# Output product of graph attention in a four-layer stack: fp16 high and low parts in place of fp32

### Which function is being tuned?

```python
def _L0_gnn_ref(x, adj, Wq, Wk, Wv, Wo):       # x is the layer-normed input
    q = heads(x @ Wq)
    k = heads(x @ Wk)
    v = heads(x @ Wv)
    scores = jnp.einsum('bhnd,bhmd->bhnm', q, k) / sqrt_dk
    mask = adj.astype(bool)[:, None]
    scores = jnp.where(mask, scores, -jnp.inf)
    attn = jax.nn.softmax(scores, axis=-1)
    out = jnp.einsum('bhnm,bhmd->bhnd', attn, v)
    out = out.transpose(0, 2, 1, 3).reshape(b, n, d)
    return jax.nn.relu(out) @ Wo
...
x = x + _L0_gnn_ref(_layernorm(x, axis=-1), adj, L0_gnn_Wq, L0_gnn_Wk, L0_gnn_Wv, L0_gnn_Wo)
x = x + _L0_ffn_ref(_layernorm(x, axis=-1), L0_ffn_gate_w, L0_ffn_experts)
x = x + _L1_gnn_ref(adj, _layernorm(x, axis=-1), L1_gnn_W1, L1_gnn_att_src1, L1_gnn_att_dst1, L1_gnn_b1, L1_gnn_W2, L1_gnn_att_src2, L1_gnn_att_dst2, L1_gnn_b2)
x = x + _L1_ffn_ref(_layernorm(x, axis=-1), L1_ffn_expert_weights, L1_ffn_expert_biases, L1_ffn_mixer_w, L1_ffn_mixer_b)
```

### What was edited?

ScalarE's fp32 copy of the turned rows oT becomes a scaled write of their fp16 high part; VectorE writes the fp16 low part from the same PSUM bank, behind the frame's first row maxima; and the product with Wo becomes three fp16 terms (high x high, high x low, low x high) of two chunks each, for each of the two row tiles. Wo is split once at the start. The output's scale in the residual addition follows. The helpers low_part and split_product exist already.

```diff
--- before.py
+++ after.py
@@ -124,6 +124,7 @@
         wo_sb = sb("wo_sb", [P, KD, D])
         gw_sb = sb("gw_sb", [P, KD, NE])
         gw_hi, gw_lo = (sb(s, [P, KD, NE], F16) for s in ("gw_hi", "gw_lo"))
+        wo_hi, wo_lo = (sb(s, [P, KD, D], F16) for s in ("wo_hi", "wo_lo"))
         w1_hi, w1_lo = (sb(s, [P, KD, H1 * F1], F16) for s in ("w1_hi", "w1_lo"))
         watt_hi, watt_lo = (sb(s, [P, KD, 2 * H1], F16) for s in ("watt_hi", "watt_lo"))
         w2_sb = sb("w2_sb", [P, KF, D + 2])
@@ -183,7 +184,7 @@
         probsT_hi = pair("probsT_hi", [P, 4, NT, P], F16)
         probsT_lo = pair("probsT_lo", [P, 4, NT, P], F16)
         o_sb = pair("o_sb", [P, NT, D])
-        oT = pair("oT", [P, KD, N])
+        oT_hi, oT_lo = (pair(s, [P, KD, N], F16) for s in ("oT_hi", "oT_lo"))
         x1 = pair("x1", [P, NT, D])
         stage.close()
 
@@ -292,10 +293,10 @@
 
         (mask_ready, z_ready, z_turned, zT_ready, zT_lo_ready, var_ready, rstd_ready, z2_ready, z2_turned, z2T_ready,
          z2T_lo_ready, var2_ready, rstd2_ready, qk_made, q_kept, v_made, v_hi_kept, v_lo_kept, o_made, o_ready,
-         o_turned, oT_ready, y_made, x1_ready, gates_made, gates_kept) = (event(s, 2) for s in (
+         o_turned, oT_hi_ready, oT_ready, y_made, x1_ready, gates_made, gates_kept) = (event(s, 2) for s in (
             "mask_ready", "z_ready", "z_turned", "zT_ready", "zT_lo_ready", "var_ready", "rstd_ready", "z2_ready",
             "z2_turned", "z2T_ready", "z2T_lo_ready", "var2_ready", "rstd2_ready", "qk_made", "q_kept", "v_made",
-            "v_hi_kept", "v_lo_kept", "o_made", "o_ready", "o_turned", "oT_ready", "y_made", "x1_ready", "gates_made",
+            "v_hi_kept", "v_lo_kept", "o_made", "o_ready", "o_turned", "oT_hi_ready", "oT_ready", "y_made", "x1_ready", "gates_made",
             "gates_kept"))
         scores_made, max_ready, exp_done = (event(s, 8) for s in ("scores_made", "max_ready", "exp_done"))
         turn_made, turn_kept_v, turn_kept_a = (event(s, 16) for s in ("turn_made", "turn_kept_v", "turn_kept_a"))
@@ -660,7 +661,8 @@
                     unit_exps(3)
                 if has(-1):
                     act.wait_ge(o_turned.sem, o_turned.now(p, q + 1))
-                    nc.scalar.copy(oT[q][:, :, :], work2(q)).then_inc(oT_ready.sem, 1)
+                    nc.scalar.activation(oT_hi[q][:, :, :], work2(q), ACT.Copy, scale=1 / PROB_SPLIT)\
+                        .then_inc(oT_hi_ready.sem, 1)
                 if has(0):
                     keep_probs(i, g, 2)
 
@@ -877,8 +879,9 @@
                 if has(-2):
                     pe.wait_ge(oT_ready.sem, oT_ready.now(i - 1, g + 1))
                     for t in range(NT):
-                        ins = product(work2(g)[:, t, :], lambda c: oT[g][:, c, t * P:t * P + P],
-                                      lambda c: wo_sb[:, c, :], KD)
+                        ins = split_product(work2(g)[:, t, :],
+                                            lambda a, c: (oT_hi, oT_lo)[a][g][:, c, t * P:t * P + P],
+                                            lambda b, c: (wo_hi, wo_lo)[b][:, c, :])
                     ins.then_inc(y_made.sem, 1)
                 if has(-1):
                     values(p, q, 1)
@@ -898,7 +901,7 @@
                 if has(1):
                     if not has(0):
                         pe.wait_ge(weights_in, 5 * 16)
-                        pe.wait_ge(setup_step, 8)
+                        pe.wait_ge(setup_step, 10)
                     pe.wait_ge(zT_lo_ready.sem, zT_lo_ready.now(j, h + 1))
                     for w, at in (((wq_hi, wq_lo), 0), ((wk_hi, wk_lo), KD)):
                         for m in range(KD):
@@ -1178,7 +1181,7 @@
             nc.vector.memset(eb_sb[:, :], 0.0).then_inc(zeros_ready, 1)
             nc.vector.memset(minus_one[:, :], -1.0).then_inc(zeros_ready, 1)
             v.wait_ge(zeros_ready, 4)
-            SETUP_STEPS = 8
+            SETUP_STEPS = 10
 
             class Links:
 
@@ -1214,7 +1217,8 @@
             def split_weights():
                 v.wait_ge(weights_in, 5 * 16)
                 for n, (full, hi, lo) in enumerate(((wq_sb, wq_hi, wq_lo), (wk_sb, wk_hi, wk_lo),
-                                                    (wv_sb, wv_hi, wv_lo), (gw_sb, gw_hi, gw_lo))):
+                                                    (wv_sb, wv_hi, wv_lo), (gw_sb, gw_hi, gw_lo),
+                                                    (wo_sb, wo_hi, wo_lo))):
                     nc.vector.tensor_scalar(hi[:, :, :], full[:, :, :], SPLIT, None, ALU.mult).then_inc(setup_step, 1)
                     v.wait_ge(setup_step, 2 * n + 1)
                     low_part(lo[:, :, :], full[:, :, :], hi[:, :, :], SPLIT).then_inc(setup_step, 1)
@@ -1253,6 +1257,10 @@
 
                 if has(0):
                     row_max1(0)
+                if has(-2):
+                    v.wait_ge(oT_hi_ready.sem, oT_hi_ready.now(i - 1, g + 1))
+                    low_part(oT_lo[g][:, :, :], work2(g), oT_hi[g][:, :, :], 1 / PROB_SPLIT)\
+                        .then_inc(oT_ready.sem, 1)
                 if has(-1):
                     probs_low(p, q, 2)
                 if has(1):
@@ -1268,7 +1276,7 @@
                     v.wait_ge(xk_loaded[g].sem, xk_loaded[g].now(i - 1))
                     v.wait_ge(y_made.sem, y_made.now(i - 1, g + 1))
                     v.wait_ge(x1_stored[g].sem, x1_stored[g].before(i - 1))
-                    nc.vector.scalar_tensor_tensor(out=x1[g][:, :, :], in0=work2(g), scalar=1 / (SPLIT * PROB_SPLIT),
+                    nc.vector.scalar_tensor_tensor(out=x1[g][:, :, :], in0=work2(g), scalar=1 / SPLIT ** 2,
                                                    in1=x_keep[g][:, :, :], op0=ALU.mult, op1=ALU.add)\
                         .then_inc(x1_ready.sem, 1)
                 if has(1):
```

### What did one profiled run look like?

The page is one execution under the profiler, slowest core; times in us unless marked ns, Lnnn a source line. Parts: engine busy times, 40 slices in busy tenths (PEclk is TensorE's granted clock), DMA queues, the critical chain, the costliest instruction groups (busy, mean ns, idle before and its releaser), DMA issues.

```text
span 1920.9 us, 40676 instructions
## 1 busy us (share of the span) xinstructions
PE 1615.0 (84%) x13504; PEld 1189.9 (62%) x13504; DVE 1450.3 (75%) x4436; ACT 1058.2 (55%) x3028; POOL 420.6 (22%) x312
## 2 busy tenths in 40 slices
PE   4999999999999610578899899889889989988997
PEld 3788888888888500366566556656556655665663
DVE  3899989999989588347866866776786686677666
ACT  2787877777878310245545544554554554455450
POOL 1111111111111010421322232232132223123210
PEclk8999999999999655689999999999999999999998
DMA  2212122212121130110110110111011011011000
GB/s 72 66 62 76 60 70 67 73 64 73 63 69 48 51 123 10 66 33 7 39 44 5 44 38 5 44 38 32 17 38 44 5 44 38 11 38 38 22 6 17
DMA packets 85508, 84.56 MB, mean 44 GB/s; under 512 B 6528, under 2 KB 84360, under 8 KB 85208
## 3 DMA queue, kind: packets, MB, share of 16 engines
q1 hardware_dynamic: 85176, 83.22, 13.5%
q0 software_dynamic: 288, 0.79, 0.1%
HBM read 58.26 MB, written 25.72 MB: 44 GB/s over the span
## 4 chain that ended last, share of the span: by engine, by line
PE 41%; DVE 35%; issue 13%; ACT 8%; DVEq 1%; POOL 1%; DMA 1%; POOLq 0%; SPq 0%; ACTq 0%
PE work L812 8%; PE big L979 7%; PE big L812 6%; DVE probs L1507 5%; DVE masked L1248 4%; PE big L842 4%; DVE probsT_lo L1211 3%; PE big L823 3%; DVE acc L1537 3%; DVE hpre L1624 2%; DVE z L1206 2%; DVE stats L1196 2%; PE big L1077 2%; PE turn L855 2%; PE big L806 2%
## 5 line engine op out<-in xcount | busy, mean ns | idle before, releaser
L1537 DVE SCALAR_TENSOR_TENSOR acc<-big,coef_low,acc 128x256 f32<-128x256 f32 x512 | 246.7, 482 | 114.9 <-PE big L979 104.0
L630 ACT ACTIVATE probs<-masked,negmax 128x256 f32<-128x256 f32 x512 | 253.7, 510 | 30.0 <-DVE negmax L1248 30.0
L1248 DVE CUSTOM_DVE_ANT_0 masked<-big,mask_nm 128x256 f32<-128x256 f32 x512 | 186.3, 420 | 31.7 <-issue 11.6
L812 PE MATMUL work<-xl,probsT 128*128 128x128 f32 (+1 forms) x1280 | 192.1, 305 | 2.4 <-ACT probsT L756 1.5
L812 PEld LDWEIGHTS work<-xl,probsT 128*128 128x128 f32 x1280 | 175.5, 198 | 17.7 <-ACT probsT L756 4.1
L588 POOL TENSOR_TENSOR wide_masked<-wide,mask_ds 128x1024 f32<-128x1024 f32 x64 | 149.8, 2352 | 160.7 <-DVE negmax L1507 129.4
L611 ACT ACTIVATE probs<-probs,negmax 128x256 f32<-128x256 f32 x320 | 158.9, 499 | 36.7 <-DVE negmax L1507 36.2
L1211 DVE SCALAR_TENSOR_TENSOR probsT_lo<-turn,probsT_hi 128x512 f16<-128x512 f32 x256 | 164.4, 684 | 16.6 <-ACT probsT_hi L620 16.1
L1507 DVE CUSTOM_DVE_ANT_0 probs<-wide_masked,relu 128x256 f32<-128x256 f32 x320 | 140.2, 488 | 40.1 <-ACT relu L686 35.4
L979 PE MATMUL big<-ew_hi,z_hi 128*128 128x512 f16 x512 | 152.8, 380 | 15.7 <-DVE acc L1537 13.8
L506 POOL TENSOR_TENSOR rstd<-var,minus_half 128x2 f32<-128x2 f32 x64 | 45.1, 704 | 541.6 <-DVE var L1202 541.5
(11 more groups left out here) (246 smaller groups left out, 3660.2 us busy)
## 6 DMA issues: line engine op xcount, KB each, us to landing
x_in<-in_x_dram SPq DMA_DIRECT2D x32, 256.0 KB, 2.7
adj_in<-in_adj_dram SPq DMA_DIRECT2D x32, 256.0 KB, 2.9
x_keep<-in_x_dram SPq DMA_DIRECT2D x32, 256.0 KB, 2.7
x_dram<-x SPq DMA_DIRECT2D x32, 256.0 KB, 2.2
z_dram<-z SPq DMA_DIRECT2D x32, 256.0 KB, 2.2
z<-z_dram SPq DMA_DIRECT2D x32, 256.0 KB, 4.2
adj_in<-in_adj_t_dram SPq DMA_DIRECT2D x32, 256.0 KB, 4.3
x_keep<-x_dram SPq DMA_DIRECT2D x32, 256.0 KB, 2.9
```

The source lines that it names most:

```text
L630: ins = nc.scalar.activation(probs[u % 2][:, k, :], masked[u % 2][:, k, :], ACT.Exp, bias=negmax[g][:, u, k:k + 1], scale=-1.0, accum_out= ...
L812: ins = nc.tensor.matmul(dst, lhs(c), rhs(c), start=(c == 0), stop=(c == chunks - 1))
L1248: ins = nc.vector.tensor_tensor_reduce(masked[u % 2][:, k, :], big4(0 if u == 0 else 1)[:, k, :], mask_nm[g][:, k % 2, :], -1.0, -2 * MASK ...
L1537: ins = nc.vector.scalar_tensor_tensor(out=acc[g][:, t, :], in0=bank[m % 2][:, b * D:b * D + D], scalar=coef_low[g][:, t, 2 * two + b:2 * ...
```

### What were the times without the change?

| | |
|---|---|
| time, median of 3 runs | 1920.87 us (1918.32 to 1924.47) |
| the profiled execution | 1922.66 us, its span 1920.9 us |
| TensorE matmuls (PE) | 1615.0 us busy, 84% |
| TensorE weight loads (PEld) | 1189.9 us busy, 62% |
| VectorE (DVE) | 1450.3 us busy, 75% |
| ScalarE (ACT) | 1058.2 us busy, 55% |
| GpSimd (POOL) | 420.6 us busy, 22% |
| chain that ended last | PE 41%, DVE 35%, issue 13%, ACT 8% |

### Did it help?

The edit cost 4.5% of the run time.

The changed kernel takes 2006.7 us (median of 4 runs, 2002.2 to 2007.2) against 1920.5 us for the kernel before: ratio 1.0447, 95% interval 1.0422 to 1.0472, which is 86 us slower. The prediction was 1958 us with a range up to 1978 us.

What follows compares the result with a forecast made beforehand. The prediction took the first loop as bound by the chain passing between nearly full VectorE and TensorE; a likeliest delay of 1.15 us a frame, 37 us over 32 frames, on 1920.9 us gave 1958 us, between 1937 and 1978 us.

Steps and rivals of the forecast that it cites:

- The place behind the maxima delays the product: First loop: the output product, formerly started before the first row maximum ended, can start only at about 301.97 us.
- The z transposes start 1.6 us later in each frame, and slack takes up part of it, so 1.15 us remain: First loop: z transposes move from 303.36 to near 305.0 us; after slack, likeliest 1.15 us a frame, 37 us.
- The fp16 product saves 0.36 us a frame: TensorE's output product, first loop: twelve fp16 matmuls cost 1.37 us a frame against 1.73 us in fp32.
- The product started at 299.63 us: Kernel before, first loop: the product began before VectorE finished the frame's first row maximum at 301.37 us.
- VectorE's pass costs 0.60 us a frame: First loop: the new 128x512 low part from PSUM adds 0.60 us a frame, 19 us in all, the least to remain.
- The weight split costs about 1 us once: Outside the frames: splitting the weight adds about 1 us, once.

### Why was the prediction right in direction and wrong in size?

The kernel became 86 us slower because of where the new VectorE pass stands in VectorE's program order, and not because of what it costs. It stands behind the four row maxima at the head of the frame, and TensorE's output product waits for it. With that pass moved ahead of the maxima, and all other work of the change kept, the kernel took 1923.7 us against 1919.6 us for the kernel before beside it. The wait costs in two ways: about 45 us at the full clock, and about 38 us because TensorE's clock falls behind it. The forecast was 37 us, all of it delay at the full clock.

- **"The place behind the maxima delays the product": right, and tested by itself.** With nothing but a wait of the fp32 product for those maxima added to the kernel before, it took 1977.2 us, 57.6 us more.
- **"The z transposes start 1.6 us later in each frame, and slack takes up part of it, so 1.15 us remain": the second half was wrong.** With the clock held up by 18 matmuls that nothing reads, put into TensorE's wait, a pair of frames lasts 41.8 us (20.7 and 21.1) against 38.3 us (18.9 and 19.4) in the kernel before: over 1.7 us a frame, no less than the shift. The slack that was counted did not show itself. The free time of an engine (VectorE 1.7 us a frame) is not slack on the path: TensorE first waits 2.2 us for VectorE's low part, and VectorE then waits 2.2 us on average for the scores that stand in TensorE's list behind the product (1.59 us in a frame at the full clock, 2.76 us in one with the lowered clock). These two waits follow each other, and both engines become less busy: in 100 us TensorE fell from 96.08 to 88.08 us and VectorE from 90.92 to 81.97 us. That the delay passes from one wait to the other is read from the traces; what the runs measured is its size.
- **The clock: not in the prediction's sum at all, and worth 38 us.** This is the step that weighs most, a term put at nothing without a reason. Behind idle times of 2 to 2.5 us before the product, the granted clock fell from 1.00 to 0.50 (2.4 to 1.2 GHz) in about every second frame, for about 6 us of full work. The eight score matmuls took 2.08 us there and 1.13 us otherwise, and 14 of 31 frames lasted 23 us or more, the others at most 21.1 us. With 18 matmuls put into the wait, the clock was 1.00 and the kernel took 1969.2 us instead of 2006.7 us. The trace of before had shown the seed of it: mean clock 0.98 in two stretches of 100 us in the middle of the loop, and frames of 21.0 us twice. The Trainium skill, "TensorE: Matmul & The Clock Gate", section "HAM oscillation — how this bites in real kernels", describes a kernel in which TensorE waits for DMA between bursts of matmuls and each burst starts at the low clock. The trace agrees in part: the clock was at 0.50 behind the wait in 14 of 31 frames and not in each, and the wait here was for VectorE.
- **"The fp16 product saves 0.36 us a frame": right, and slightly too little.** From its first matmul to the first matmul behind it the fp16 product took 1.32 us against 1.73 us for the fp32 one, 0.41 us less. Over 32 frames that is 13 us, small beside the wait.
- **"The product started at 299.63 us": misread, without weight.** The row has seven of the product's eight matmuls; the first started at 299.42 us. The sum goes by the start of the z transposes and does not use it.
- **"VectorE's pass costs 0.60 us a frame": right as a bound.** A pass of that shape alone in the same place cost 17.7 us, 0.55 us for each of 32 frames, though nothing waited for it. With the low part moved ahead of the maxima, where the change costs 4 us, the pass and the product's saving nearly cancel; that the saving is what offsets the pass fits in size (17.7 less 13 us) but was not measured by itself.
- **"The weight split costs about 1 us once": right.** The first q and k products began at 22.84 us instead of 21.70 us.

So the 86 us are about 38 us of lowered clock (2006.7 less 1969.2 us), about 45 us of the delay at the full clock (1969.2 less 1923.7 us), and 3 to 4 us of work. The forecast of 37 us left out the first, and took too little for the second by granting slack; the range, up to 1978 us, had room for the second but not for both. What stays open is why the clock falls in every second frame and not in each. The length of the idle time alone does not decide it: over most of the loop idle times of 1.96 and 2.46 us took turns and the fall came behind the longer, but in the first frames it came behind the ones of 1.96 us and not behind those of 2.51 and 2.47 us.

### What carries over to other kernels?

When an operand moves to another engine, first look at where its producer stands in that engine's list, and what the consumer did meanwhile: the same pass cost 86 us behind four row maxima and 4 us in front of them. Do not count an engine's idle share as slack for a shift; ask whether the engine that is delayed is itself awaited later in the same frame by the one that delayed it. And a new wait of about 2 us on a TensorE that was 96% busy had a second price here, the clock, nearly as large as the first. The size of it stood in no row of the profile before, but its granted clock already dipped, to 0.98 in two stretches, which was a reason to put the term into the sum. The Trainium skill, "Perfetto Trace Analysis", section "Optimization Strategy", advises finding the gaps on the engine concerned and what releases them, and making those dependencies start sooner; here that was one block moved by one place.

### What did the runs show of the hardware?

- Useless matmuls can pay: 18 extra ones of 128x256 fp16 in a wait, 2.13 us in each full frame, made the kernel 37.6 us faster, since they kept the granted clock at 1.00.
- In one loop the clock fell behind single idle times of TensorE of 1.96 us (at 94.87 us) and of 2.46 us (at 340.75 us), and stayed at 1.00 behind one of 2.51 us (at 118.67 us). Where it fell it was at 0.50 for about 6 us in which TensorE was busy throughout (6.00 of 6.00 us).
- VectorE's 128x512 pass from fp32 to fp16 took the same with both inputs in SBUF (688 ns) as with the first in PSUM (687 ns); the second input was fp32 in the one case and fp16 in the other.
